# State-space scan cut into source pieces of 64 tokens, on four quarters of the TensorE array

**Profile.** The page is one execution under the profiler, slowest core; times in us unless marked ns, Lnnn a source line. Parts: engine busy times, 40 slices in busy tenths (PEclk is TensorE's granted clock), DMA queues, the critical chain, the costliest instruction groups (busy, mean ns, idle before and its releaser), DMA issues.

```text
span 1688.6 us, 33239 instructions
## 1 busy us (share of the span) xinstructions
PE 1659.4 (98%) x8672; PEld 1309.9 (78%) x8672; DVE 1305.9 (77%) x2015; ACT 1008.9 (60%) x1990; POOL 530.0 (31%) x460
## 2 busy tenths in 40 slices
PE   8998999999999999999999999999999999899998
PEld 6886777777777777777777777777777777688876
DVE  6876888789878977888788778877887688863334
ACT  6556775577557755775577557755775577432221
POOL 2463442244224422442244224422442243210000
PEclk9999999999999999999999999999999999999999
DMA  4235553155325532553255225522552254022100
GB/s 163 94 119 157 130 132 86 47 133 131 81 48 135 129 79 53 134 130 76 56 131 133 72 59 129 135 69 60 131 134 66 58 130 120 1 75 73 33 19 37
DMA packets 176126, 159.57 MB, mean 94 GB/s; under 512 B 68960, under 2 KB 151136, under 8 KB 175968
## 3 DMA queue, kind: packets, MB, share of 16 engines
q1 hardware_dynamic: 176096, 159.22, 36.5%
HBM read 150.23 MB, written 8.91 MB: 94 GB/s over the span
## 4 chain that ended last, share of the span: by engine, by line
PE 85%; DVE 5%; issue 4%; ACT 4%; DMA 1%; DVEq 0%; POOL 0%; SPq 0%; ACTq 0%; POOLq 0%
PE ip L1049 48%; PE ip L1203 17%; PE yp L1153 9%; PE ip L1260 3%; PE tr L1137 3%; PE yp L1049 3%; DVE xc L724 1%; DVE m_sb L822 1%; PE df L1090 1%; ACT sq L580 1%; DVE yt_lo L835 1%; PE yp L1196 1%; ACT yt_hi L539 1%; ACT df L531 1%; ACT df L529 0%
## 5 line engine op out<-in xcount | busy, mean ns | idle before, releaser
L1049 PE MATMUL ip<-x_hi,w_hi 128*128 128x512 f32 x1264 | 519.6, 411 | 4.1 <-DVE xc L724 2.2
L1049 PE MATMUL ip<-x_hi,w_lo 128*128 128x512 f32 x1264 | 501.0, 396 | 0.0
L1049 PE MATMUL ip<-x_lo,w_hi 128*128 128x512 f32 x1264 | 500.6, 396 | 0.0
L724 DVE SCALAR_TENSOR_TENSOR xc<-ip,prm,xc 128x510 f32<-128x510 f32 (+2 forms) x432 | 317.9, 745 | 31.8 <-ACT xc L456 14.4
L529 ACT ACTIVATE df<-cum_i,neg_cum_j 128x256 f32<-128x256 f32 x512 | 240.7, 470 | 124.8 <-DVE m_sb L822 116.1
L822 DVE SCALAR_TENSOR_TENSOR m_sb<-df,g_sb 128x384 f32<-128x384 f32 x512 | 271.0, 552 | 35.4 <-ACT df L531 26.9
L1049 PEld LDWEIGHTS ip<-x_hi,w_hi 128*128 128x128 f32 x1264 | 238.6, 189 | 64.9 <-issue 10.5
L1049 PEld LDWEIGHTS ip<-x_hi,w_lo 128*128 128x128 f32 x1264 | 238.7, 189 | 58.0
L1049 PEld LDWEIGHTS ip<-x_lo,w_hi 128*128 128x128 f32 x1264 | 239.1, 189 | 49.1
L390 POOL TENSOR_TENSOR work<-work 128x512 f32 (+1 forms) x128 | 187.9, 1488 | 203.0 <-DVE work L829 203.0
L321 POOL TENSOR_TENSOR w_lo<-w_raw,w_hi 128x1024 fp32r<-128x1024 f32 x71 | 156.6, 2205 | 243.7 <-ACT w_hi L435 242.7
(11 more groups left out here) (115 smaller groups left out, 2075.5 us busy)
## 6 DMA issues: line engine op xcount, KB each, us to landing
w_raw<-in_pack SPq DMA_DIRECT2D x64, 514.5 KB, 3.6
wo_raw<-out_pack SPq DMA_DIRECT2D x64, 257.0 KB, 2.7
cum_i<-cum_scratch SPq DMA_DIRECT2D x128, 128.0 KB, 2.4
cum_i<-cum_scratch SPq DMA_DIRECT2D x128, 112.0 KB, 2.4
cum_i<-cum_scratch SPq DMA_DIRECT2D x128, 96.0 KB, 2.3
cum_i<-cum_scratch SPq DMA_DIRECT2D x128, 80.0 KB, 2.2
cum_i<-cum_scratch SPq DMA_DIRECT2D x128, 64.0 KB, 2.3
g_scratch<-work SPq DMA_DIRECT2D x8, 768.0 KB, 3.6
```

The costliest lines, as they stand in the source:

```text
L724: dve.scalar_tensor_tensor(o[:, :, s:], i[:, :, :L - s], prm[:, par, col + 3 - s:col + 4 - s], o[:, :, s:], ALU.mult, ALU.add).then_inc(co ...
L1049: last = pe.matmul(bank, r(w[:, par, at:at + P]), r(x[:, c, q * HALF:(q + 1) * HALF]), start=(n == 0), stop=(n == 3 * KC - 1))
```

**Starting point.**

| what | value |
| --- | --- |
| time, median of 3 runs (range) | 1686.73 us (1686.31 to 1687.73) |
| profiled execution: own time, span | 1690.41 us, 1688.6 us |
| TensorE (PE) busy | 1659.4 us, 98% of the span |
| VectorE (DVE) busy | 1305.9 us, 77% |
| ScalarE (ACT) busy | 1008.9 us, 60% |
| GpSimd (POOL) busy | 530.0 us, 31% |
| granted TensorE clock, mean | 0.996 |
| share of TensorE in the chain that ended last | 85% |
| one burst, in the chain of waits (one group's out projection) | 438.84 to 486.50 us |

**Task.**

```python
zxbcdt = hidden_states @ in_proj_w.T                     # gate, x, B, C, dt
xBC = silu(conv4(xBC) + conv_b)                          # causal, 4 taps, per channel
dt = softplus(dt + dt_bias);  xs = x * dt;  cum = cumsum(-exp(A_log) * dt)
# within a batch, for target token i and source token j <= i, per head:
y[i] = sum_j (C[i] . B[j]) * exp(cum[i] - cum[j]) * xs[j]  +  D * x[i]
y = rmsnorm_per_group(y * silu(gate)) * norm_w
return y @ out_proj_w.T
```

**Change tried.** The scan's sources (rows of `m_sb`) were tiles of 128 tokens of one batch: 256 target columns for the first tile and 128 for the second, and each of the two heads used one half of the array's columns. Now a tile of 128 rows holds a piece of 64 tokens of two batches, with 256, 192, 128 and 64 target columns for the four pieces of a batch; matmuls of 64 rows by 64 columns address a quarter of the array each (two batches, two heads). A score row is 320 columns instead of 384. The tokens of x, gate, xs, cum and the residual lie in the order (piece, batch) where they lay in the order (batch, token); the gate projection reads its moving operand in that order. The skip term and silu are computed per batch of the pair, over both half-blocks. TensorE runs both gate units and then all eight transposes; VectorE runs both silus between the two skip terms and the products with dt a block later. The broadcast loads of the cumulative sums follow the pieces.

```diff
-SC = L + P
+Q = P // 2
+NCH = L // Q
+PAIR = 2
+SC = 5 * Q
+def piece(c):
+    v = 0 if c in (0, 3) else 1
+    n = L - c * Q
+    o = 0 if c < 2 else SC - n
+    return v, slice(o, o + n)
...
             def load_cum(k, q):
-                rows = cum_scratch.rearrange("q (k h) (b t) -> k q (h b) t", h=2, b=2)[k, q]
-                to_rows = cum_i[:, q, :, :, :].rearrange("p h b c -> p (h b) c")
-                for p in range(0, P, STAIR):
-                    for to, of in ((p, p), (L + p, P + p)):
-                        n = L - of
-                        sp.dma_start(to_rows[p:p + STAIR, :, to:to + n],
-                                     rows[:, of:L].unsqueeze(0).broadcast_to([STAIR, 4, n])).then_inc(cum_in[q], 16)
+                rows = cum_scratch.rearrange("q (k h) (b t) -> k q h b t", h=2, b=PAIR)[k, q]
+                for b in range(PAIR):
+                    for c in range(NCH):
+                        v, cols = piece(c)
+                        for o in range(0, Q, STAIR):
+                            n = L - c * Q - o
+                            sp.dma_start(cum_i[b * Q + o:b * Q + o + STAIR, q, :, v, cols.stop - n:cols.stop],
+                                         rows[:, b, L - n:L].unsqueeze(0).broadcast_to([STAIR, 2, n])).then_inc(cum_in[q], 16)
...
             def gated(k, q, par, kk, g):
-                pool.wait_ge(y_free, k * 2 + (q + 3))
+                pool.wait_ge(y_free, k * 2 + 4)
...
-            def decay(k, b, heads=(0, 1)):
-                act.wait_ge(cum_in[b // 2], k * 128 + 128)
+            def decay(k, v, heads=(0, 1)):
+                q, half = v // 2, v % 2
+                act.wait_ge(cum_in[q], k * 256 + 256)
                 for h in heads:
-                    u, head = 2 * b + h, bass.ds(k * 2 + h, 1)
+                    u, head = 2 * v + h, bass.ds(k * 2 + h, 1)
                     act.wait_ge(m_done, k * 8 + (u + 1))
-                    act.activation(df[:, u % 2, 0:L], cum_i[:, b // 2, h, b % 2, 0:L], ACT.Exp,
-                                   bias=neg_cum_j[:, 2 * b, head])
-                    act.activation(df[:, u % 2, L:SC], cum_i[:, b // 2, h, b % 2, L:SC], ACT.Exp,
-                                   bias=neg_cum_j[:, 2 * b + 1, head]).then_inc(exp_done, 1)
+                    for c in ((0, 3), (1, 2))[half]:
+                        _, cols = piece(c)
+                        last = act.activation(df[:, u % 2, cols], cum_i[:, q, h, half, cols], ACT.Exp,
+                                              bias=neg_cum_j[:, 4 * q + c, head])
+                    last.then_inc(exp_done, 1)
...
             def one(k, par, g, ahead=True, last=False):          # VectorE
-                score(k, 2, 0)
+                score(k, 2, 1)
+                x_times_dt(k, 0, par)
+                score(k, 3, 0)
                 x_times_dt(k, 1, par)
-                score(k, 2, 1)
-                score(k, 3, 0)
                 score(k, 3, 1)
...
                 y_skip(k, 0, par)
+                if last and ahead:
+                    rest(g, 0)
                 if ahead:
+                    x_silu(k + 1, 0, nxt)
                     x_silu(k + 1, 1, nxt)
                 y_skip(k, 1, par)
...
             def scan(k, b, par):                                 # TensorE
                 if b % 2 == 0:
                     pe.wait_ge(tr_free, k * 2 + (5 + q))
-                    pe.wait_ge(y_free, k * 2 + (q + 1))
+                    pe.wait_ge(y_free, k * 2 + 2)
                 pe.wait_ge(m_done, k * 8 + (2 * b + 4))
-                for j in range(2):
+                for c in ((0, 3), (1, 2))[b % 2]:
+                    _, cols = piece(c)
                     for h in range(2):
-                        cols = slice(0, L) if j == 0 else slice(L, SC)
-                        last = pe.matmul(yp[h * HD:(h + 1) * HD, q, o + j * P:o + L],
-                                         xs[:, par, 2 * b + j, h * HD:(h + 1) * HD],
-                                         m_sb[:, 2 * b + h, cols], start=(j == 0), stop=(j == 1),
-                                         skip_group_check=True)
+                        for p in range(PAIR):
+                            rows = slice(p * Q, (p + 1) * Q)
+                            last = pe.matmul(yp[h * HD:(h + 1) * HD, p, q * L + c * Q:(q + 1) * L],
+                                             xs[rows, par, 4 * q + c, h * HD:(h + 1) * HD],
+                                             m_sb[rows, 2 * b + h, cols], start=(c == 0), stop=(c == 2),
+                                             skip_group_check=True)
...
                 if ahead:
                     for q in range(2):
                         unit(k + 10, par, 2 + q)
+                    for q in range(2):
                         turn(k + 1, q, 1 - par)
```

More of the change, by code:

```diff
@@ L51, in build @@
           down_scale, causal, ident_in, out):
-    g_scratch = nc.dram_tensor("g_scratch", [NG, P, BATCH * SC], F32).ap()
+    g_scratch = nc.dram_tensor("g_scratch", [NG, P, 2 * PAIR * SC], F32).ap()
     cum_scratch = nc.dram_tensor("cum_scratch", [2, NH, HALF], F32).ap()
@@ L76, in build @@
         h_sb = work[:, 0:FB * TOK].rearrange("p (k t) -> p k t", k=FB)
-        g_stage = work[:, 0:2 * BATCH * SC].rearrange("p (r b c) -> p r b c", r=2, b=BATCH)
+        g_stage = work[:, 0:2 * BATCH * SC].rearrange("p (r v c) -> p r v c", r=2, v=2 * PAIR)
         dt_relu, dt_e, dt_l, dt_t = (work[:, (3 + i) * TOK:(4 + i) * TOK] for i in range(4))
@@ L83, in build @@
         dt_tok = sb("dt_tok", [P, TT, NH])
-        g_sb = sb("g_sb", [P, BATCH, SC])
+        g_sb = sb("g_sb", [P, 2 * PAIR, SC])
         cum_i = sb("cum_i", [P, 2, 2, 2, SC])
@@ L93, in build @@
         red = sb("red", [P, P])
-        mask = sb("mask", [P, SC])
+        mask = sb("mask", [P, 2, SC])
         ident = sb("ident", [P, P])
@@ L128, in build @@
         ip_done, ip_free = sem("ip_done"), sem("ip_free")
-        dt_pool = sem("dt_pool")
+        dt_pool, cum_turned = sem("dt_pool"), sem("cum_turned")
         dt_act, dt_dve, dt_ready = sem("dt_act"), sem("dt_dve"), sem("dt_ready")
@@ L134, in build @@
         tr_done, tr_free = sem("tr_done"), sem("tr_free")
-        exp_done, m_done, diag_done = sem("exp_done"), sem("m_done"), sem("diag_done")
+        exp_done, m_done, scan_go, diag_done = sem("exp_done"), sem("m_done"), sem("scan_go"), sem("diag_done")
         y_free, y_mul = sem("y_free"), sem("y_mul")
@@ L170, in bc_act, with by_piece, in_pieces, one_of_pairs @@
             return x_act if par else g_act
+        def by_piece(x):
+            return x.rearrange("p (b c t) -> p c b t", b=PAIR, c=NCH)
+        def in_pieces(x):
+            return x.rearrange("p (c b t) -> p c b t", b=PAIR, c=NCH)
+        def one_of_pairs(x, p):
+            return x.rearrange("p (s b t) -> p b s t", b=PAIR, t=Q)[:, p]
+        def xq(q):
+            return xc[:, :, q * L:(q + 1) * L]
         def chunk_tile(c):
@@ L186, in _ @@
             sp.dma_start(w_raw[:, 1, :], bc_pack[0]).then_inc(raw_in[1], 16)
-            sp.dma_start(mask[:, :], causal).then_inc(c_in, 16)
+            sp.dma_start(mask[:, :, :], causal).then_inc(c_in, 16)
             sp.dma_start(ident[:, :], ident_in).then_inc(c_in, 16)
@@ L333, in mask_g @@
             def mask_g(g, par):
[L334 to L337, removed]
+                for v in range(2 * PAIR):
+                    pool.wait_ge(g_evac, g * 4 + (v + 3))
+                    o = g_stage[:, par, v, :].rearrange("p (a c) -> p a c", a=5)
+                    m = mask[:, v % 2, :].rearrange("p (a c) -> p a c", a=5)
                     pool.tensor_tensor(o, o, m, ALU.mult).then_inc(g_masked, 1)
@@ L363, in _ @@
             pool.wait_ge(dt_pool, 1)
-            pool.tensor_tensor(dt_l[:, :], dt_l[:, :], dt_e[:, :], ALU.mult).then_inc(dt_pool, 1)
+            pool.tensor_tensor(dt_t[:, :], dt_l[:, :], dt_e[:, :], ALU.mult).then_inc(dt_pool, 1)
             mask_g(4, 0)
@@ L367, in _ @@
             pool.wait_ge(dt_pool, 2)
-            pool.tensor_tensor(dt_l[:, :], dt_l[:, :], dt_relu[:, :], ALU.add).then_inc(dt_ready, 1)
-            pool.wait_ge(dt_ready, 1)
-            pool.tensor_scalar(dt_t[:, :], dt_l[:, :], rate[:, 0:1], -1.0, ALU.mult, ALU.mult).then_inc(dt_pool, 1)
+            for q in range(2):
+                o = slice(q * HALF, (q + 1) * HALF)
+                pool.tensor_tensor(in_pieces(dt_l[:, o]), by_piece(dt_t[:, o]), by_piece(dt_relu[:, o]),
+                                   ALU.add).then_inc(dt_ready, 1)
+            for q in range(2):
+                o = slice(q * HALF, (q + 1) * HALF)
+                pool.wait_ge(dt_ready, q + 1)
+                pool.tensor_scalar(by_piece(dt_t[:, o]), in_pieces(dt_l[:, o]), rate[:, 0:1], -1.0, ALU.mult,
+                                   ALU.mult).then_inc(dt_pool, 1)
             mask_g(5, 1)
@@ L455, in tap0 @@
                     act.wait_ge(bc_done, c + 1)
```

(153 more changed lines are left out.)

5 lines of the change are left out of this document (1 added, 4 removed).

**Effect.** Slower: a run takes 9.0% more time than it did.

The changed kernel takes 1840.06 us (median of 4 runs, 1839.53 to 1840.47) against 1686.77 us before: ratio 1.0904, 95% interval 1.089 to 1.0917. It is 153 us slower. From the page of the kernel after: its span, the engines' busy time, the chain that ended last (by engine, then by line) and the group of the decays on ScalarE.

A forecast was written before the change was run, and what follows sets the result against it. The prediction took TensorE to bound the kernel before (15.03 us a block) and the SyncE queue to exceed it after; losing 12 us and gaining 3.6 us a group gave about +68 us over 8 groups: 1755 us, range 1655 to 1790.

The forecast's parts named there:

- The scan shrinks by a sixth; four quarters overlap as two halves did.: TensorE's scan, 2.75 us a block: score columns fall from 8 x 384 to 8 x 320, saving 0.45 us, 29 us over 64 blocks.
- The cost is of each issue, not of its size.: SyncE queue: a load issue takes 317 ns whatever its row length, issues 0.49 us apart, so half-size loads cost as much.
- 32 loads and two weight loads need about 16.7 us a block on the queue.: SyncE queue, each block: 32 cumulative loads in place of 16, plus weight loads, take 16.7 us against TensorE's 14.6 us.
- A group loses 12 us on the queue and gains 3.6 in its scans, so +8.4 us.: Each group, burst hiding some: queue needs 120 us where TensorE's schedule has about 108; scans give back 3.6 us.
- The sum is over eight equal groups.: Whole kernel: the net loss of a group, counted alike for 8 groups, gives about +68 us.
- Or the queue stays inside the period and the time is 1658 us.: Rival on the SyncE queue: half-row issues cost about half, the scan's gain stands, about 1658 us; faster had chance 0.29.

**Why the prediction missed: the mechanism was right, its size was less than half.**

**Cause of the outcome.** The SyncE queue sets the pace of a block. The new scan needs its cumulative sums in pieces that don't share rows between the two batches of a pair, so each block issues 32 loads where it issued 16. An issue stands 0.50 us from the next although the rows of these loads differ eightfold in length. With two weight loads and the turn of the loop that is a block of 17.8 us against 15.03 before. It is shown, not argued: the kernel before, with only its loads split in two by head, went from 1686 to 1819 us, and the changed kernel, with the loads of a block back at 16, went from 1840 to 1679 us.

**"The scan shrinks by a sixth; four quarters overlap as two halves did."** Right, slightly large. With TensorE setting the pace the scan took 2.34 us where it had taken 2.75, with 64 matmul records in place of 32, and the block fell by 0.39 us where 0.45 was forecast. The Trainium skill, "TensorE: Matmul & The Clock Gate", Part 3 (packing small matmuls), says that small matmuls addressed to different tiles of the array run concurrently. The trace agrees: the scan took 2.34 us, and full overlap of the four quarters, at 5/6 of 2.75 us, would have given 2.29.

**"The cost is of each issue, not of its size."** Right for what the change does (an issue's own time was 317 ns before and after, with half the bytes), and the step that called the direction. Beyond the change it isn't the whole rule: loads of 16 rows took no less (315 ns at least, median 354), but loads of 64 rows took 598 ns. The same skill's page "DMA: Bandwidth & Descriptors", section "Rules for kernel authors", advises one transfer in place of two on disjoint partition halves and says of several issuing engines that they only save sequencer issue time. The first holds here on the grounds of issue time: with each load of the kernel before split in two, by rows or by head, the kernel took 101 and 133 us more. That several issuing engines would help no run here shows.

**"32 loads and two weight loads need about 16.7 us a block on the queue."** This is the step that failed: the term was too low by 1.1 us, and it is paid in nearly every block. The 32 issues stand 0.50 us apart, 16.1 us from the first to where a 33rd would stand, and not 15.7; the weight loads and the turn of the loop take 1.6 to 1.9 us, and not 1.0. The forecast took one pitch of 0.49 us from two neighbours and gave the two weight loads the same pitch. In the changed kernel the last cumulative issue of one block and the first of the next stand 2.07 us apart (577.09 to 579.16), of which one pitch is 0.50.

**"A group loses 12 us on the queue and gains 3.6 in its scans, so +8.4 us."** Measured +17.8 us a group, as a mean of the last seven. The 1.1 us a block come back about seven times, nearly 8 us of the missing 9.4. The rest is smaller: the scans gave 0.39 us a block, 3.1 us, and TensorE now waits at the start of a burst, mostly 0.9 us. That wait has this form on TensorE in the changed kernel (start us, us, what, idle before and its releaser):

```profile
484.82 0.38 PE L1250 MATMUL yp<-ones,red 128*128 128x1 f32 x2 [0.87 <-DVE red L917]
```

By the code, the sum of squares for the burst needs the last block's gated product, which now waits for both skip terms; so the reduction ends 0.87 us after TensorE could use it. It is there too with 16 loads of 64 rows a block, so it belongs to the new order and not to the longer block. It is not always 0.9 us: in that run it was between 0.88 and 1.98 us at the first seven bursts, 9.4 us in all, and the longest was at the first:

```profile
273.92 0.38 PE L1252 MATMUL yp<-ones,red 128*128 128x1 f32 x2 [1.98 <-DVE red L919]
```

The kernel before had one shorter wait in a burst, for another product of VectorE:

```profile
453.66 0.35 PE L1196 MATMUL yp<-ones,red 128*128 128x1 f32 x2 [0.32 <-DVE yt_lo L835]
```

**"The sum is over eight equal groups."** The first group isn't like the others: no burst stands before it in which the queue could get ahead. Its eight scans began within 133.6 us (153.56 to 287.15), those of the second group within 121.7 us (350.37 to 472.03), where the first block behind the burst took 14.6 us. Prologue and first group together lost 25 us where the forecast gave 8.

**"Or the queue stays inside the period and the time is 1658 us."** Not what happened. The changed kernel with 16 loads of 64 rows a block, which puts the queue inside the period (14.4 us of 14.64), shows what the rest of the change is worth: 1679 us, a gain of 7 us or 0.4% by the medians (11.7 us between the two profiled executions, 1688.6 and 1676.9 us), of the 29 us in the 1658. The block's 0.39 us would make 25 us in 64 blocks. The waits in the bursts, 9.4 us where the kernel before had 2.3 in the same seven, take 7 us back. Of the 18 us left the traces show 11.7 and the medians 7, so 6 to 11 us stay unsettled; from the start of the first burst (268.9 us) to the last one's end (1483.2) a group was 1.4 us shorter than before (270.7 and 1494.9), where 3.1 less 1.0 would be 2.1.

**Not the cause of the loss:** the order of silus, skip terms and dt products a block later. It stayed in the run with 16 loads of 64 rows a block, and TensorE's block was 14.64 us. Nor the bytes: that run moved more (165.64 MB against 157.32 on that queue) and was 161 us faster. The number of packets rises and falls with the number of loads in every run, so the times alone don't part the two. The traces do: in the changed kernel the packets took 32.6% of the time of the 16 DMA engines (36.5% before), a cumulative load landed 2.0 us after its issue in the median (2.3 before), and within a block the issues stood end to end, waiting for no other engine. Nor TensorE's clock: its mean granted clock was 0.973 in the changed kernel against 0.996, but the kernel before with each load split into two of 16 rows lost 101 us at 0.995.

**What to carry to other kernels.**

Count the DMA issues of a loop body and multiply by the distance between two of them on end in the trace (0.50 us here): the page's busy table doesn't list the queue at all, and an engine that is "not in the profile" can be at two thirds of a period (16 x 0.5 + 1.9 us of 15.03 in the kernel before). A layout that halves the compute tile can split the loads that feed it, as here; price the issues before the flops. Read the period of a queue from one mark to the same mark a block later, with the loop's turn in it, and not as a count times a pitch.

**What the runs showed of the hardware.**

- The cost of an issue isn't proportional to rows, runs or bytes. Row counts of 16 and 32 took at least 315 and 314 ns, 32 rows of 2 or of 4 runs both 317 ns in the median, 64 rows of 2 runs 598 ns; a weight load of 128 plain rows took 0.35 us. What the 64-row broadcast load does in its extra 280 ns stays open.
- A wait of TensorE can be followed by a slower clock. In the changed kernel, after 2.1 us without matmuls at the end of a slow group the granted clock fell to near the lower of its two levels (1.2 GHz, with 2.4 the upper) for 3.4 us; eight matmuls stood 0.43 us apart in place of 0.235, 1.6 us in all. Not every such wait is: in the changed kernel with 16 loads of 64 rows a block, the first 24 matmuls of a burst took 5.71 us behind a wait of 1.98 us and 7.26 us behind one of 1.61 us. Columns, for the changed kernel: stretch, its length, busy time (and count) of TensorE, its weight loads, VectorE, ScalarE and GpSimd, granted clock, DMA share, GB/s.

```profile
465.30:467.40 2.10, 0.13 (x1) 0.00 (x0) 1.14 (x3) 1.91 (x6) 0.00 (x0) 1.00 0.92 294
467.50:470.90 3.40, 3.40 (x8) 2.66 (x9) 3.37 (x7) 3.38 (x8) 0.00 (x0) 0.53 0.50 131
```
